# Spreading three rows over the partitions by TensorE instead of by loads

### What does this kernel compute?

```python
# two batch rows for each core: x (2, 112, 512), ctx (2, 375, 512)
x = x + self_attn(layernorm(x))                    # 16 heads of 32, with Wdown/Wup folded in
hs = layernorm(x)
q = hs @ Wq.T + bq                                 # cross-attention
k = ctx @ Wk.T + bk
v = ctx @ Wv.T + bv                                # bv: 512 values, for every context row
p = softmax(clip(where(attend, q k^T / sqrt(32), -1e4), -50, 50))
delta = rs * ((p v) @ Wo.T + bo)                   # rs: one number, clipped to 0 .. 0.3
delta = (delta - mean) / sqrt(var + 1e-5) * gamma + beta
x = x + delta
h = fwht(silu(n @ W1.T) * (n @ W3.T)) / sqrt(2048) # n = layernorm(x), 2048 wide
out = x + h @ W2.T
...
```

### What does the change do?

The three rows are loaded by ScalarE's queue, 2 KB each, into one partition of `work`. TensorE multiplies a column of ones with each row and so writes it to 125 or 112 partitions of three PSUM banks, and VectorE copies the banks to `bv`, `gamma` and `beta`, one copy after each of its first three pairs of splits. Of the 30 warming matmuls 15 stay ahead of this and 5 come behind it. The three loads that repeated a row (250 KB, 224 KB and 224 KB) leave the queue of SyncE.

```diff
--- before.py
+++ after.py
@@ -43,7 +43,7 @@
 PIECES = FT // W2T
 UNITS = NB * HQ
 WORK = 6400
-WARM = 30
+WARM = 15
 
 
 
@@ -97,7 +97,7 @@
     return [part[index] for part in pair]
 
 
-SEMS = ("zeroed padded consts_done ident_in diag_in had_in small_in bv_in wide_in bo_in "
+SEMS = ("zeroed padded consts_done ident_in diag_in had_in small_in row_in spread wide_done bo_in "
         "stats_done aggr_done veps_done rstd_done xn_done xt_ready xt_hi_done xt_lo_done "
         "folds_ready folds_done q_ready qraw_done qf_ready q_done k_ready k_done v_ready v_done "
         "ck_ready ck_done cv_ready cv_done "
@@ -154,7 +154,7 @@
         gamma, beta = gamma_beta[0:T, 0:D], gamma_beta[0:T, D:2 * D]
         bv = sb("bv", [KP, D])
         bo = sb("bo", [1, D])
-        ones = sb("ones", [KP, T])
+        ones = sb("ones", [KP, KP])
         eps, minus_half = sb("eps", [P, NB]), sb("minus_half", [P, NB])
         bq, bk = sb("bq", [P, KC]), sb("bk", [P, KC])
         mask, maskf, bound = sb("mask", [KP, NB * KT], I32), sb("maskf", [KP, NB * KT]), sb("bound", [KP, NB * KT])
@@ -178,6 +178,9 @@
         e = work[0:T, 3712:3712 + 2 * QT].rearrange("t (b h q) -> t b h q", b=2, h=HQ)
         pt = work[0:T, 4608:4608 + 2 * QT].rearrange("t (b n) -> t b n", b=2)
         oraw = work[:, 5504:5504 + NB * QT].rearrange("p (j n) -> p j n", j=NB)
+
+
+        wide_rows = work[0:1, 1024:1024 + 3 * D].rearrange("p (n d) -> p n d", n=3)
 
 
         e2 = work[0:KP, 0:2 * HQ * QT].rearrange("p (b h n) -> p b h n", b=2, h=HQ)
@@ -258,11 +261,8 @@
                 sp.dma_start(down_bd[r, r], dram["wdown_t"]).then_inc(s["diag_in"], 16)
                 sp.dma_start(up_bd[r, r], dram["wup"]).then_inc(s["diag_in"], 16)
             load("wq", (1,))
-            sp.dma_start(bv[:], dram["bv"].to_broadcast([KP, D])).then_inc(s["bv_in"], 16)
             for name in ("wk", "wv", "ctx1", "wo"):
                 load(name)
-            sp.dma_start(gamma, dram["gamma"].to_broadcast([T, D])).then_inc(s["wide_in"], 16)
-            sp.dma_start(beta, dram["beta"].to_broadcast([T, D])).then_inc(s["wide_in"], 16)
             sp.dma_start(bo[:], dram["bo"]).then_inc(s["bo_in"], 16)
             sp.dma_start(had[:], dram["had"]).then_inc(s["had_in"], 16)
             sp.wait_ge(s["k_ready"], 2)
@@ -338,7 +338,7 @@
             inverse_deviation(1, 0)
             for u in range(HQ + 2, UNITS):
                 normalise(u)
-            pool.wait_ge(s["wide_in"], 32)
+            pool.wait_ge(s["wide_done"], 3)
             add_beta(0)
             inverse_deviation(1, 1)
             add_beta(1)
@@ -354,7 +354,7 @@
 
             def unread(out, n):
                 for _ in range(n):
-                    pe.matmul(out[0:T, 0:T], ones[:], ones[:], start=True, stop=True)
+                    pe.matmul(out[0:T, 0:T], ones[:, 0:T], ones[:, 0:T], start=True, stop=True)
 
             def transpose_x(r, j, out):
                 pe.wait_ge(s["xn_done"], NB * r + j + 1)
@@ -490,7 +490,7 @@
                 w, out = weight("xo"), out_bank(j, 0)[0:T, :]
                 pe.wait_ge(s["on_done"], 2 * j + 1)
                 pe.wait_ge(s["bo_in"], 16)
-                pe.matmul(out, ones[0:1, :], bo[:], start=True, stop=False)
+                pe.matmul(out, ones[0:1, 0:T], bo[:], start=True, stop=False)
                 for c in range(KC):
                     pe.wait_ge(s["cot_lo"], 2 * j + c // 2 + 1)
                     split_ready("xo", c // 2)
@@ -557,10 +557,16 @@
 
             pe.wait_ge(s["consts_done"], 1)
             unread(bank[7], WARM)
+
+            pe.wait_ge(s["row_in"], 48)
+            for n, rows_ in enumerate((KP, T, T)):
+                pe.matmul(bank[4 + n][0:rows_, :], ones[0:1, 0:rows_], wide_rows[:, n], start=True, stop=True).then_inc(s["spread"], 1)
+            unread(bank[7], WARM // 3)
             pe.wait_ge(s["padded"], 2 * NB)
             for c in range(KC):
                 keys_by_channels(c)
 
+            pe.wait_ge(s["wide_done"], 3)
             for kt in range(KT):
                 context_values(0, kt, bank[4 + kt], (0, 1))
             context_values(0, 0, bank[4], (2, 3))
@@ -768,6 +774,8 @@
                     part = slice(4 * quad, 4 * quad + 4)
                     act.activation(hid_all[:, j, 0, part], fly_all[:, j, 1, part], ACT.Copy).then_inc(s["hid_hi_done"], 1)
 
+            for n, name in enumerate(("bv", "gamma", "beta")):
+                act.dma_start(wide_rows[:, n], dram[name]).then_inc(s["row_in"], 16)
             for part in range(4):
                 split_hi("xk", part)
                 split_hi("ctx0", part)
@@ -934,7 +942,6 @@
 
             def delta_gamma(j):
                 dve.wait_ge(s["yaggr_done"], j + 1)
-                dve.wait_ge(s["wide_in"], 32)
                 dve.wait_ge(s["xt_ready"], 4)
                 dve.memset(fence[:], 0.0)
                 dve.scalar_tensor_tensor(out=xn[:, j], in0=out_bank(j, 0)[0:T, :], scalar=ymv[:, j, 0:1], in1=gamma,
@@ -1005,6 +1012,11 @@
             for part in range(4):
                 split_lo("xk", part)
                 split_lo("ctx0", part)
+                if part < 3:
+
+                    dst = (bv[:], gamma, beta)[part]
+                    dve.wait_ge(s["spread"], part + 1)
+                    dve.tensor_copy(dst, bank[4 + part][0:dst.shape[0], :]).then_inc(s["wide_done"], 1)
             split_lo("xv", 0)
             for j in range(NB):
                 dve.wait_ge(x_in[j], 16)
@@ -1024,7 +1036,6 @@
             x_lo(0, 0, bank[7])
             x_lo(0, 1, bank[0])
             split_lo("wq")
-            dve.wait_ge(s["bv_in"], 16)
             for kt in range(KT):
                 context_values(0, kt, bank[4 + kt])
             dve.wait_ge(s["folds_ready"], 1)
```

### Where does the old version spend its time?

How to read it: one execution, slowest core, us unless ns; L and a number is a source line. 1 busy time by engine, 2 the same in 40 slices (tenths; PEclk the granted TensorE clock), 3 DMA queues, 4 the chain that set the end, 5 groups by cost and what they waited for, 6 DMA issues and landing times.

```text
span 221.7 us, 4230 instructions; the slowest of 8 cores (210.2 to 221.7 us)
## 1 busy us (share of the span) xinstructions
PE 197.1 (89%) x1740; PEld 168.5 (76%) x1740; DVE 136.5 (62%) x249; ACT 97.9 (44%) x212; POOL 17.5 (8%) x43
## 2 busy tenths in 40 slices
PE   8999981599899797597999965999999999999993
PEld 8997880496678565396998645799999999977672
DVE  0456624524658754582869677568967757997701
ACT  3434501626868564145676104518555412760300
POOL 1002000000330530300000030021000000000000
PEclk9999997589999999969599997699999999999998
DMA  4987979728980050504100046041055432000101
GB/s 93 263 211 180 194 183 241 194 103 237 230 291 4 3 187 2 189 0 141 54 3 3 3 135 244 3 138 52 4 191 183 152 122 116 0 0 0 37 8 41
DMA packets 10025, 24.59 MB, mean 111 GB/s; under 512 B 2040, under 2 KB 3320, under 8 KB 10006
## 3 DMA queue, kind: packets, MB, share of 16 engines
q1 hardware_dynamic: 10006, 24.32, 38.5%
HBM read 23.85 MB, written 0.46 MB: 110 GB/s over the span
## 4 chain that ended last, share of the span: by engine, by line
PE 64%; DVE 10%; DMA 9%; SPq 8%; issue 3%; ACT 2%; POOL 1%
PE bank L91 16%; PE bank L93 15%; PE bank L92 14%; DMA raw<-in_wk 9%; PE bank L484 5%; PE bank L468 4%; SPq L241 2%; DVE fly L992 2%; DVE fly L991 2%; PE bank L441 2%; SPq L259 1%; SPq L258 1%; PE bank L543 1%; PE bank L539 1%; PE bank L493 1%
## 5 line engine op out<-in xcount | busy, mean ns | idle before, releaser
L853 DVE TENSOR_TENSOR slot_lo<-raw,slot_hi 128x1024 fp32r<-128x1024 f32 (+3 forms) x48 | 51.9, 1108 | 26.0 <-ACT slot_hi L681 26.0
L681 ACT ACTIVATE slot_hi<-raw 128x1024 fp32r<-128x1024 f32 (+3 forms) x48 | 44.8, 967 | 25.2 <-DMA raw<-in_wk 11.9
L91 PE MATMUL bank<-xt_hi,slot_hi 128*128 128x224 f32 x112 | 34.1, 304 | 9.4 <-DVE slot_lo L853 8.1
L91 PE MATMUL bank<-slot_hi,xt_hi 128*112 128x256 f32 (+1 forms) x88 | 30.3, 345 | 2.8 <-DVE xt_lo L868 1.5
L92 PE MATMUL bank<-xt_lo,slot_hi 128*128 128x224 f32 x112 | 32.4, 289 | 0.0
L93 PE MATMUL bank<-xt_hi,slot_lo 128*128 128x224 f32 x112 | 32.3, 289 | 0.0
L91 PEld LDWEIGHTS bank<-xt_hi,slot_hi 128*128 128x128 f32 x112 | 23.3, 208 | 10.6 <-issue 7.1
L93 PE MATMUL bank<-slot_hi,xt_lo 128*112 128x256 f32 (+1 forms) x88 | 28.5, 323 | 0.0
L92 PE MATMUL bank<-slot_lo,xt_hi 128*112 128x256 f32 (+1 forms) x88 | 28.4, 323 | 0.0
L92 PEld LDWEIGHTS bank<-xt_lo,slot_hi 128*128 128x128 f32 x112 | 23.3, 208 | 0.4 <-issue 0.4
L93 PEld LDWEIGHTS bank<-xt_hi,slot_lo 128*128 128x128 f32 x112 | 23.2, 207 | 0.0
(11 more groups left out here) (110 smaller groups left out, 327.1 us busy)
## 6 DMA issues: line engine op xcount, KB each, us to landing
raw<-in_f SPq DMA_DIRECT2D x16, 512.0 KB, 4.8
raw<-in_g SPq DMA_DIRECT2D x8, 512.0 KB, 4.3
raw<-in_xk SPq DMA_DIRECT2D x4, 256.0 KB, 7.4
raw<-in_xv SPq DMA_DIRECT2D x2, 512.0 KB, 8.8
raw<-in_wq SPq DMA_DIRECT2D x2, 512.0 KB, 9.2
raw<-in_wk SPq DMA_DIRECT2D x2, 512.0 KB, 19.8
raw<-in_wv SPq DMA_DIRECT2D x2, 512.0 KB, 19.8
raw<-in_wo SPq DMA_DIRECT2D x8, 128.0 KB, 8.6
```

Source lines behind the costliest of these rows:

```text
L91: pe.matmul(out, w[0], m[0], start=start, stop=False, skip_group_check=skip)
L681: act.activation(hi, raw, ACT.Copy).then_inc(slot_hi[SLOT[name]], 1)
L853: dve.tensor_tensor(lo, raw, f32(hi), ALU.subtract).then_inc(slot_lo[SLOT[name]], 1)
```

### How long did it take before?

| | |
|---|---|
| median of 3 runs (lowest, highest) | 224.14 us (223.59, 224.29) |
| the profiled execution: time, span of its slowest core (core 0) | 223.69 us, 221.7 us |
| spans of the 8 cores | 210.2 to 221.7 us |
| busy share of TensorE, VectorE, ScalarE, GpSimd | 89%, 62%, 44%, 8% |
| share of the chain that ended last: TensorE, VectorE, DMA, SyncE's issues | 64%, 10%, 9%, 8% |
| of that the load of `wk` | 9% |

### What was expected?

It took the kernel, where the change acts, to be bound by its one queue of loads. Gains of 1.2 + 1.0 + 0.5 = 2.7 us, with 0.2 us charged for the opening, led to 221.6 us, range 218.0 to 224.2.

### What happened to the run time?

Change in run time: -3.6%.

The changed kernel takes 216.06 us (215.78 to 216.13), beside 224.21 us before: a ratio of 0.9637, 95% interval 0.9615 to 0.966. The profiled execution took 215.78 us, its slowest core (core 2) spans 213.8 us, and all cores lie between 208.8 and 213.8 us, where they lay between 210.2 and 221.7.

The account below looks back on a forecast made before the run.

Parts of the forecast that it names:

- where the path ran: Loads ahead of the key weights: TensorE stands idle for these, so the whole 1.2 us lies on the path setting the end.
- the price of the load: Value bias in the load queue: taking 250 KB out ahead of the key weights gains 1.2 us at about 202 GB/s.
- allowance of 1.0 us for an uneven spread: Value bias load: its wait was far longer than 250 KB need, so uneven spreading may have cost 1 us more.
- The 0.5 us for the halved clock and the later norm rows: After TensorE's gap: 0.5 us gained from less time at the halved clock and 448 KB of norm rows going later.
- the opening as good as free: Opening: three added matmuls and copies cost 0.2 us, as the first real matmul stays near 9 us and copies mostly hide.
- The rival: Opening: small rows land late, keys start 3 us or more late with a cold clock, 225.5 us; slower had chance 0.10.

### Why was the prediction right about the way and wrong about the size?

**The main cause.** The 8.15 us come from the queue of loads being rid of one load, that of the value bias, which wrote one row of 2 KB to 125 partitions. Put back into the changed kernel as a load that nobody reads, it takes the time from 216.1 to 223.5 us, all of the gain; put back for 128 partitions, it leaves 216.1 us. In the kernel before, the same load to 128 partitions gives 216.7 us, from 125 different rows 213.5 us, and from row 0 of that same table 223.7 us. It does the harm only with both, a partition count that leaves most DMA engines without a share and a source row that all reads hit: each read of that row took about 0.3 us where different rows took 0.13 (estimates from when the loads landed), and 5 engines had 25 such reads each where 16 engines had 8. The key weights queued behind it landed 18.7 to 20.8 us after their issue on the slowest core, and 6.7 to 7.4 us after the change. This did not befall every core: in the profiled execution before, one core of the eight had these weights after 8.8 to 9.6 us. Why it escaped stays open.

**Right: where the path ran.** The prediction said that the queue holds the key weights back, that TensorE stands idle for them, and that what leaves the queue ahead of them lies on the path. TensorE stood idle 6.6 us there, and after the change it waits for no part of these weights on the slowest core. VectorE's wait for the bias was not itself the loss: with the load put back for nobody to read, it waited for no bias and the time was lost all the same.

**Wrong: the price of the load.** The step that failed priced the bias by its bytes, 250 KB at 202 GB/s or 1.2 us, with an allowance of 1.0 us for an uneven spread. On the slowest core the bias landed at 35.66 us, 9.1 us after the second half of the query weights `wq`, queued just ahead of it, whose copy by ScalarE began as it landed:

```profile
26.59 1.06 ACT L681 ACTIVATE slot_hi<-raw 128x1024 fp32r<-128x1024 f32 x1 [0.66 <-DMA raw<-in_wq]
```

With 128 partitions, or with different rows, it was 2.6 and 3.3 us. The prediction saw that the wait was far longer than the bytes need, and named the uneven spread, but its 2.2 us were a quarter of those 9.1 us and a third of the wait of 6.7 us that it had read. The rate was off too: it came from the 2.54 us between the two halves of the key weights, which the bias load was holding up; with the bias on 128 partitions the halves landed 1.28 us apart. From the start of the query projection to the first scores the kernel spent 26.5 us before and 15.6 us after, 10.9 us less.

**Wrong: the clock and the rest.** The 0.5 us for the halved clock and the later norm rows were too little as well. Before, TensorE's granted clock stood at 0.50 (1.2 GHz) from 40 to 45 us and averaged 0.68 of full speed from 40.5 to 50 us, after the gap of 6.6 us. The engine was busy for 8.62 of those 9.5 us, and 0.32 of 8.62 is 2.8 us, an estimate of what the gap cost beyond itself. TensorE's waits for low parts of weights between the two marks, 8.1 us with that gap in them, and these 2.8 us make up the 10.9 us. After the change there is no such gap, and the clock there is 1.00. The norm rows were not taken out alone, but no gain from them shows: with them still loaded and the bias read from different rows the kernel took 213.5 us, without all three loads and with the old opening 214.8 us, on two chips.

**Wrong: the opening as good as free.** 0.2 us were charged, as the first real matmul was to stay near 9 us: 5.5 us for the 20 warming matmuls and 2.5 us for the three that spread the rows. On six of the eight cores in the profiled execution it began at 10.95 us or later and took 0.66 us in place of 0.42. On the slowest core TensorE's granted clock was 0.93 from 6 to 8 us and 0.50 from 8 to 14 us, though the engine had been busy all the while. There the warming matmuls took 7.0 us and the spreading ones 3.5 us, and the first real matmul began at 11.00 us, in place of 9.04 on the slowest core before. On a core whose clock held it began at 9.37 us. Without the three loads and with the old opening the kernel took 214.8 us, against 216.1 us with the new opening and the unread load to 128 partitions: some 1.4 us, though the scatter of the two leaves the size open. The query projection starts 3.1 us later than before the change, and only part of that can be put down to the opening.

**The rival.** Rows that land late and hold up the opening, for a time of 225.5 us, did not come about: the spreading began at 5.67 us, right behind the warming. The cold clock that it named did come, but with the rows there in time.

### What carries over to other kernels?

A load is not priced by its bytes alone: look at when it landed after its neighbour in the queue, and take that whole time as what may be won. A row that is repeated over partitions is better priced by reads per engine (here 25 against 8) times the time of one read. Where one row is repeated for a count like 125 partitions, load 128, or lay the rows out in memory: here either brought about as much as the detour through TensorE (216.7 and 213.5 us against 216.1), with no matmul or copy. When a queue ends in a long tail at a low, level share, as here at three tenths, ask whether a few engines are carrying what all should. Look at more than the slowest core: a core without the loss, in the same execution, shows what is to be had.

### What did the runs show of the hardware?

- One row of 2 KB read for 125 partitions landed 8.1 to 9.1 us after the load ahead of it, one row for 128 partitions 2.6 us, 125 different rows 3.3 us. The 2 KB packets took 0.33 us in the mean with row 0 of a table for 125 partitions, 0.40 us with one row for 128, and 0.12 us with different rows. Why reads of one row are slow stays open.
- The slow reads did not come on every core: they spared one core of eight in the kernel before and three of eight with row 0 of the table for 125 partitions (`wk` after 7.6 to 11.8 us, against 14.4 to 19.2 us on the other five). What spared them stays open.
- The damage was not confined to the load: the two halves of `wk` landed 2.4 and 4.9 us after the bias on the slowest core before, and the queue's tail ran on to 49 us.
- After the change TensorE's clock fell to half in the opening with the engine busy throughout: granted 0.50 from 8 to 14 us on core 2, while core 0 ran the same instructions at 1.00 and began the real work at 9.37 us. It fell on six of the eight cores, and on none in the kernel before or in the one without the three loads, both of which have the old opening. The new opening differs in its matmuls with one row of weights (1 partition by 125 columns) and in half as many warming matmuls ahead of them; no run tells the two apart.
